# Two cross-attentions of a Perceiver block: context rows scaled later, eight early score tiles, and a reordered first prologue

### What is the reference?

```python
    def _L0_xattn_ref(x, context, Wq, Wk, Wv, Wo, bo):
        HEADS = 8
        DIM_HEAD = 64
        SCALE = DIM_HEAD ** (-0.5)
        B, Nq, _ = x.shape
        q = (x @ Wq).reshape(B, Nq, HEADS, DIM_HEAD)
        k = (context @ Wk).reshape(B, context.shape[1], HEADS, DIM_HEAD)
        v = (context @ Wv).reshape(B, context.shape[1], HEADS, DIM_HEAD)
        sim = jnp.einsum('bihd,bjhd->bhij', q, k) * SCALE
        attn = jax.nn.softmax(sim, axis=-1)
        out = jnp.einsum('bhij,bjhd->bihd', attn, v)
        out = out.reshape(B, Nq, HEADS * DIM_HEAD)
        return out @ Wo + bo

    def _L1_xattn_ref(x, latents, mask, ln_x_g, ln_x_b, ln_l_g, ln_l_b, qn_g, kn_g, Wq, Wkv, Wlkv, Wo, bo):
        DIM_IN, DIM_LAT, DIM_HEAD = (96, 128, 64)
        INNER = max(DIM_LAT, DIM_IN)
        HEADS = INNER // DIM_HEAD
        SCALE = DIM_HEAD ** (-0.5)
        RMS_EPS = 1e-08
        LN_EPS = 1e-05
        def layernorm(x, g, b):
            mu = jnp.mean(x, axis=-1, keepdims=True)
            var = jnp.mean((x - mu) ** 2, axis=-1, keepdims=True)
            return (x - mu) * jax.lax.rsqrt(var + LN_EPS) * g + b
        def rmsnorm(x, gamma):
            norm = jnp.sqrt(jnp.sum(x * x, axis=-1, keepdims=True)) * x.shape[-1] ** (-0.5)
            return x / jnp.maximum(norm, RMS_EPS) * gamma
        b, n, _ = x.shape
        m = latents.shape[1]
        xn = layernorm(x, ln_x_g, ln_x_b)
        ln = layernorm(latents, ln_l_g, ln_l_b)
        q = ln @ Wq.T
        kv = jnp.concatenate([xn @ Wkv.T, ln @ Wlkv.T], axis=1)
        k, v = (kv[..., :INNER], kv[..., INNER:])
        split_heads = lambda t: t.reshape(t.shape[0], t.shape[1], HEADS, DIM_HEAD).transpose(0, 2, 1, 3)
        q, k, v = (split_heads(q), split_heads(k), split_heads(v))
        qn = rmsnorm(q, qn_g) * SCALE
        kn = rmsnorm(k, kn_g)
        attn = jnp.einsum('bhid,bhjd->bhij', qn, kn)
        full_mask = jnp.pad(mask, ((0, 0), (0, m)), constant_values=True)
        attn = jnp.where(full_mask[:, None, None, :], attn, -jnp.finfo(attn.dtype).max)
        attn = jax.nn.softmax(attn, axis=-1)
        out = jnp.einsum('bhij,bhjd->bhid', attn, v)
        out = out.transpose(0, 2, 1, 3).reshape(b, m, INNER)
        return out @ Wo.T + bo
```

### Which lines change?

In the second cross-attention `scale_context(j)` now waits until the tree of maxima of batch j is done, and stands behind `key_recips(j + 1)`; `EARLY` goes from 4 to 8; the reciprocal of the sums of batch j - 2 is taken between the two halves of the scaling of batch j instead of at the end of the iteration before. In the first cross-attention eight matmuls on constants run while the inputs load, only the first block of rows is turned ahead of the first queries and the context's high part is cast right behind its normalisation, and the rough maxima of the first batch are taken in eight half tiles with a last step that joins the halves, in place of four whole ones.

```diff
--- before.py
+++ after.py
@@ -240,7 +240,7 @@
         probs = sb("probs", [P, SLOTS, HS])
         ph, pl = (sb(n, [P, SLOTS, HS], F32R) for n in ("probs_high", "probs_low"))
         mx, ident_r = sb("mx", [P, 2, 4], F32R), sb("ident_r", [P, P], F32R)
-        recip = sb("recip", [P, H])
+        recip, half_mx = sb("recip", [P, H]), sb("half_mx", [P, 4, 2])
 
         on = m.mq0[0:DC + 1]
 
@@ -303,7 +303,7 @@
                     reload_T(2 + b)
                     reload_nat(b, 2 + b)
 
-                rows_turned.wait(sp, 2)
+                rows_turned.wait(sp, 3)
                 for dst, src in m.loads[m.n_first_loads:]:
                     sp.dma_start(dst, src).then_inc(rest_loaded, 16)
                 with sp.Fori(2, PAIRS) as t:
@@ -329,11 +329,11 @@
                                            m.wo0[:, h, :], start=True, stop=True)
                 ins.then_inc(nv_made, 1)
 
-            def turn_rows(pe):
-                for t in range(PAIRS):
+            def turn_rows(pe, tiles):
+                for t in tiles:
                     rows_normed.wait(pe, t + 1)
                     ins = nc.tensor.transpose(ps[:, OB + t // 4, (t % 4) * P:(t % 4 + 1) * P], m.Y[:, t, :], m.ident[:])
-                    if t % 4 == 3:
+                    if t in (0, 3, 7):
                         ins.then_inc(rows_turned.sem, 1)
 
             def first_u(pe):
@@ -349,8 +349,10 @@
             def second_u(pe, h):
 
                 pe.wait_ge(u_copied, h + 1 if h >= 2 else h + 1)
+                if h == 0:
+                    xT_ready.wait(pe, 2)
                 if h == 2:
-                    xT_ready.wait(pe, 2)
+                    xT_ready.wait(pe, 3)
                 bank = SB + h % 2
                 nc.tensor.matmul(ps[0:DC, bank, 0:3 * P], m.mq0[:, h, 0:DC], m.xT[:, P:BANK], start=True, stop=True
                                  ).then_inc(u_made, 1)
@@ -366,9 +368,8 @@
                 if r == 0:
                     pe.wait_ge(ctxT_high, 2 * j + 2)
                     pe.wait_ge(u_high, j + 1)
-                if not (isinstance(j, int) and j == 0 and r == 0):
-                    pe.wait_ge(rough_used, 4 * j + r)
-                if r == 0 and not (isinstance(j, int) and j == 0):
+                pe.wait_ge(rough_used, 4 * j + r + 5)
+                if r == 0:
                     pe.wait_ge(maxrow_written, j)
                 for c in range(4):
 
@@ -378,9 +379,23 @@
                                            cTh[0:DC, b, lo:lo + n], start=True, stop=True)
                 ins.then_inc(rough_ready, 1)
 
+            def first_rough(pe, i):
+                r, half = divmod(i, 2)
+                if i == 0:
+                    pe.wait_ge(ctxT_high, 2)
+                    pe.wait_ge(u_high, 1)
+                if i >= 2:
+                    pe.wait_ge(rough_used, i - 1)
+                for c in range(2 * half, 2 * half + 2):
+                    lo = c * BANK if c < 3 else 3 * BANK - 1
+                    n = min(BANK, CTX - lo)
+                    ins = nc.tensor.matmul(ps[:, MAXB + c, 0:n], Uh[0:DC, 0, r * P:(r + 1) * P],
+                                           cTh[0:DC, 0, lo:lo + n], start=True, stop=True)
+                ins.then_inc(rough_ready, 1)
+
             def turn_max(pe, b, j):
 
-                pe.wait_ge(rough_used, 4 * j + 4)
+                pe.wait_ge(rough_used, 4 * j + 9)
                 for r in range(4):
                     ins = nc.tensor.matmul(ps[0:1, MAXB, r * P:(r + 1) * P], mx[:, b, r:r + 1], ident_r[:],
                                            start=True, stop=True)
@@ -455,14 +470,19 @@
             @block.tensor
             def _(pe):
                 pe.sem_inc(probs_used, REUSE)
+                pe.wait_ge(buffers_set, 3)
+                for _ in range(8):
+                    nc.tensor.matmul(ps[:, SB, 0:256], m.ones[0:1, 0:P], m.ones[0:1, 0:256], start=True, stop=True)
                 pe.wait_ge(x_loaded, 32)
                 fold_queries(pe)
-                turn_rows(pe)
+                turn_rows(pe, range(0, 1))
                 first_u(pe)
-                for r in range(4):
-                    rough(pe, 0, 0, r)
-                    second_u(pe, 2 * r)
-                    second_u(pe, 2 * r + 1)
+                turn_rows(pe, range(1, PAIRS))
+                for i in range(8):
+                    first_rough(pe, i)
+                    if i >= 1:
+                        second_u(pe, i - 1)
+                second_u(pe, 7)
                 fold_values(pe)
                 turn_max(pe, 0, 0)
                 pe.wait_ge(ones_set, 7)
@@ -541,11 +561,15 @@
                 act.wait_ge(mq_made, 1)
                 nc.scalar.copy(m.mq0[:, :, 0:DC], ps[:, 0:2, :].rearrange("p b (h d) -> p (b h) d", d=P)[:, :, 0:DC]
                                ).then_inc(mq_copied, 1)
-                for h in range(2):
-                    rows_turned.wait(act, h + 1)
-                    nc.scalar.copy(m.xT[:, h * BANK:(h + 1) * BANK], ps[:, OB + h, :]).then_inc(xT_ready.sem, 1)
+                def copy_rows(part, lo, hi):
+                    rows_turned.wait(act, part + 1)
+                    nc.scalar.copy(m.xT[:, lo * P:hi * P], ps[:, OB + lo // 4, lo % 4 * P:lo % 4 * P + (hi - lo) * P]
+                                   ).then_inc(xT_ready.sem, 1)
+                copy_rows(0, 0, 1)
                 for n in range(2):
                     scale_u(act, n)
+                copy_rows(1, 1, 4)
+                copy_rows(2, 4, 8)
                 act.wait_ge(nat_loaded[0], 32)
                 nc.scalar.copy(nh[:, 0, :, 0:DC], m.ctx_nat[:, 0, :, 0:DC]).then_inc(nat_high, 2)
                 for n in range(2, 10):
@@ -634,7 +658,7 @@
                 nc.vector.tensor_copy(cTh[0:DC, b, :], ctxT[:]).then_inc(ctxT_high, 2)
 
             def take_max(dve, b, j, r):
-                dve.wait_ge(rough_ready, 4 * j + r + 1)
+                dve.wait_ge(rough_ready, 4 * j + r + 5)
                 nc.vector.tensor_reduce(mx[:, b, r:r + 1],
                                         ps[:, MAXB:MAXB + 4, :].rearrange("p c n -> p (c n)")[:, 0:CTX + 1],
                                         axis=AX.X, op=ALU.max).then_inc(rough_used, 1)
@@ -716,19 +740,25 @@
                 for t in range(PAIRS):
                     V.tensor_scalar(m.Y[:, t, :], m.X[:, t, :], mv[:, t, 0:1], rstd[:, t:t + 1], ALU.subtract, ALU.mult
                                     ).then_inc(rows_normed.sem, 1)
-                split_T_high(dve, 0, 0)
+                    if t == 0:
+                        split_T_high(dve, 0, 0)
                 dve.wait_ge(u_copied, 2)
                 split_u_high(dve, 0, 0)
-                for r in range(4):
-                    take_max(dve, 0, 0, r)
-                    if r == 2:
-
-                        dve.wait_ge(vo_loaded, 48)
-                        V.tensor_tensor(m.X[:], m.X[:], m.bo0[:].unsqueeze(1).broadcast_to([P, PAIRS, D]), ALU.add
-                                        ).then_inc(x_steps, 1)
+                for i in range(8):
+                    dve.wait_ge(rough_ready, i + 1)
+                    r, half = divmod(i, 2)
+                    V.tensor_reduce(half_mx[:, r, half:half + 1],
+                                    ps[:, MAXB + 2 * half:MAXB + 2 * half + 2, :].rearrange("p c n -> p (c n)")[
+                                        :, 0:(2 * BANK, CTX + 1 - 2 * BANK)[half]],
+                                    axis=AX.X, op=ALU.max).then_inc(rough_used, 1)
+                dve.wait_ge(rough_used, 8)
+                V.tensor_tensor(mx[:, 0, :], half_mx[:, :, 0], half_mx[:, :, 1], ALU.max).then_inc(rough_used, 1)
                 write_max(dve, 0, 0)
                 split_u_high(dve, 1, 1)
                 split_T_high(dve, 1, 1)
+                dve.wait_ge(vo_loaded, 48)
+                V.tensor_tensor(m.X[:], m.X[:], m.bo0[:].unsqueeze(1).broadcast_to([P, PAIRS, D]), ALU.add
+                                ).then_inc(x_steps, 1)
                 by_pair(dve, dve_batch)
                 for g in range(len(GROUPS)):
                     add_output(dve, PAIRS - 1, g, LAST_BANKS[g])
@@ -736,7 +766,7 @@
                 lead.part(dve, 1)
                 lead.rows(dve, 1, 7, 8)
                 norm_steps.close(chain.n)
-    for tally, n in ((var_ready, 1), (rstd_ready, 1), (rows_normed, PAIRS), (rows_turned, 2), (xT_ready, 2)):
+    for tally, n in ((var_ready, 1), (rstd_ready, 1), (rows_normed, PAIRS), (rows_turned, 3), (xT_ready, 3)):
         tally.close(n)
     for n, count in (("scores_ready", KT * BATCHES), ("exps_ready", KT * BATCHES), ("output_copied", BATCHES),
                      ("reciprocal_ready", len(GROUPS) * PAIRS), ("y_ready", len(GROUPS) * PAIRS)):
@@ -1895,12 +1925,13 @@
                 pool.wait_ge(q_summed, 2)
                 G.tensor_tensor(lat_rec[:].rearrange("p t h -> p (t h)"), lat_n2[:].rearrange("p t h -> p (t h)"),
```

(15 more changed lines are left out.)

### What does the profiler show before the change?

One profiled execution on the slowest core, in us unless ns is written; L12 is line 12 of the kernel. 1 busy time (PEld: TensorE's weight loads), 2 busy tenths in 40 slices (PEclk: granted clock), 3 DMA queues, 4 the chain that ended last, 5 costly groups with the idle time before them and its releaser, 6 DMA issues. The chain is left out here.

```text
span 1142.6 us, 20679 instructions
## 1 busy us (share of the span) xinstructions
PE 1066.3 (93%) x7107; PEld 841.0 (74%) x7129; DVE 792.3 (69%) x1909; ACT 568.5 (50%) x988; POOL 599.1 (52%) x506
## 2 busy tenths in 40 slices
PE   5999999999999989799997999798998988999998
PEld 4667777777777757556665899678898875769897
DVE  5466777767777778589974889859889875841112
ACT  2577777777767645434452333354343423552431
POOL 5365777667766656347763144386565633521110
PEclk9899999999999999999997999899999999999999
DMA  6135123112321000042201243263443402001110
GB/s 141 44 83 150 44 57 72 43 43 46 78 48 44 1 1 1 1 104 50 64 2 37 50 99 84 60 151 79 98 122 97 110 1 57 1 1 38 38 37 19
DMA packets 115857, 65.56 MB, mean 57 GB/s; under 512 B 91356, under 2 KB 110920, under 8 KB 115784
## 3 DMA queue, kind: packets, MB, share of 16 engines
q1 hardware_dynamic: 115784, 64.62, 23.5%
HBM read 63.86 MB, written 0.52 MB: 56 GB/s over the span
## 5 line engine op out<-in xcount | busy, mean ns | idle before, releaser
L565 POOL TENSOR_TENSOR l_probs_low<-l_probs,l_probs_high 128x512 fp32r<-128x512 f32 x96 | 128.5, 1339 | 130.5 <-ACT l_probs L520 130.4
L519 ACT ACTIVATE l_probs_high<-ps 128x512 fp32r<-128x512 f32 (+1 forms) x208 | 125.0, 601 | 84.8 <-PE ps L400 83.6
L638 DVE TENSOR_REDUCE l_mx<-ps 128x1 fp32r<-128x1602 f32 x64 | 116.8, 1825 | 65.9 <-PE ps L377 65.9
L2591 DVE SCALAR_TENSOR_TENSOR X<-ps,gates,X 128x128 f32<-128x128 f32 x328 | 88.4, 345 | 105.6 <-PE ps L2462 105.4
L2519 ACT ACTIVATE e_hid<-ps,e_b 128x1024 f32<-128x1024 f32 x68 | 75.9, 1118 | 115.4 <-PE ps L2452 115.4
L666 DVE TENSOR_TENSOR l_probs_low<-l_probs,l_probs_high 128x512 fp32r<-128x512 f32 (+1 forms) x112 | 119.2, 1069 | 17.4 <-ACT l_probs L520 17.1
L2462 PEld LDWEIGHTS ps<-e_w,e_hid 128*128 128x128 f32 x1088 | 125.4, 192 | 5.4 <-ACT e_hid L2519 1.9
L2462 PE MATMUL ps<-e_w,e_hid 128*128 128x128 f32 x1088 | 127.1, 276 | 1.3 <-ACT e_hid L2519 1.3
L520 ACT ACTIVATE l_probs<-ps 128x512 f32<-128x512 f32 (+1 forms) x208 | 124.0, 596 | 0.0
L1882 POOL TENSOR_TENSOR l_krec<-l_n,nhalf 128x26 f32<-128x26 f32 x16 | 71.6, 4477 | 62.5 <-DVE l_n L2216 62.4
L398 PE MATMUL ps<-l_u_high,l_ctxT_high 97*128 97x512 f32 (+1 forms) x208 | 89.7, 431 | 1.3 <-issue 0.8
(11 more groups left out here) (376 smaller groups left out, 2442.3 us busy)
## 6 DMA issues: line engine op xcount, KB each, us to landing
l_ctxT<-in_ctxT SPq DMA_DIRECT2D x32, 600.4 KB, 4.8
ctx_nat<-in_ctx SPq DMA_DIRECT2D x16, 576.0 KB
l_ctx<-in_ctx SPq DMA_DIRECT2D x16, 576.0 KB
wide_context<-in_ctx SPq DMA_DIRECT2D x9, 576.0 KB
e_w<-in_w SPq DMA_DIRECT2D x18, 256.0 KB, 3.0
e_w<-in_w SPq DMA_DIRECT2D x64, 64.0 KB, 2.0
e_context<-in_ctx SPq DMA_DIRECT2D x7, 576.0 KB
X<-in_x SPq DMA_DIRECT2D x1, 512.0 KB, 3.9
```

The lines of the kernel that those rows point to most:

```text
L519: nc.scalar.activation(ph[0:r, s, :], score, ACT.Exp).then_inc(probs_high, 1)
L565: return nc.gpsimd.tensor_tensor(out, x, high, ALU.subtract)
L638: nc.vector.tensor_reduce(mx[:, b, r:r + 1], ps[:, MAXB:MAXB + 4, :].rearrange("p c n -> p (c n)")[:, 0:CTX + 1], axis=AX.X, op=ALU.max).t ...
L2591: V.scalar_tensor_tensor(out=m.X[:, tile, :], in0=ps[:, bank + tile // 4, (tile % 4) * P:(tile % 4 + 1) * P], scalar=m.gates[:, tile, e:e ...
```

### How long did it take before?

| what | value |
|---|---|
| median of 3 runs | 1145.72 us (1143.03 to 5933.81) |
| time of the profiled execution | 1144.43 us |
| span of the profiled execution | 1142.6 us |
| busy: PE, DVE, ACT, POOL | 93%, 69%, 50%, 52% |
| first cross-attention, prologue up to the first exact scores | 0 to 33.5 us |
| second cross-attention, from the first to the last context scaling on GpSimd | 760.9 to 924.2 us |
| 785 to 895 us: busy PE, DVE, ACT, POOL | 99.96, 96.87, 46.09, 65.18 us of 110 |
| granted TensorE clock, 18.6 to 33.5, 33.5 to 40 and 785 to 895 us | 1.00, 0.53, 1.00 |

### Faster or slower?

New time over old: 0.9937, so faster.

| | before | changed |
|---|---|---|
| median, us | 1143.70 (5 runs, 1143.03 to 5933.81) | 1137.25 (5 runs, 1134.24 to 1138.89) |
| ratio, 95% interval | | 0.9937 [0.9915, 0.9958] |
| profiled execution: time and span, us | 1144.43 and 1142.6 | 1138.76 and 1136.9 |
| start of the first exact scores, us | 33.5 | 31.4 |
| start of the last step of the tree of maxima, first and last batch, us | 767.5 to 938.1 | 767.0 to 931.2 |

What follows compares the result with a forecast made beforehand. In the second cross-attention VectorE and TensorE take turns, neither full, so the step from scores to maximum bounds the batch. 10 to 11 us there plus 4 to 5 us in the first prologue, about 15 us, gave 1131 us, range 1123 to 1140.

Steps and rivals of the forecast that it cites:

- the main mechanism: Second cross-attention: GpSimd's context scaling holds back the tree's first step; scaling behind the maximum removes up to 0.96 us a batch.
- The strongest way out: Second cross-attention: squared-key sums held back beside the scaling, up to 2.3 us on VectorE per batch; ends at about 1150 us.
- The ceiling: Second cross-attention: TensorE's idle time ahead of the turned maximum, 1.0 us per batch, caps the gain; 14 us over some 15 batches.
- The price of the late reciprocal: Second cross-attention: division ends about 1 us later, stalling TensorE about 0.5 us in every second batch, 7 times, 3.5 us.
- Eight early tiles: Second cross-attention: eight early score tiles only make room for the reciprocal, since the scaling's second half still awaits the last tile.
- The prologue term: First cross-attention's prologue: earlier query product, half tiles overlapping the waits for maxima, and early matmuls win 4 to 5 us.
- The early matmuls: First prologue: matmuls run early may bring the clock up sooner, worth perhaps another 1 us.
- The product: First prologue: the first pair's query product, taking 3.22 us, can start about 0.6 us earlier.
- The half tiles: First prologue: TensorE waits 1.22 us for each of three maxima, which half tiles overlap: 3.5 us.

### Why was the prediction right, and where it missed?

The forecast was 1131 us, 15 us less than before, with a range of 1123 to 1140. The kernel takes 1137.25 us, 6.4 us less than its comparison of 1143.7. The direction, the main mechanism and the range held; the gain was forecast more than twice too large.

**Main cause: the context scaling on GpSimd no longer holds up the tree of maxima.** The forecast read this from one pair of instructions: a tree step that starts 0.9 us behind the start of the context scaling takes 2.33 us and ends 1 us behind its end. This was right. The step takes 1.09 us in all 16 batches now; in the ten batches between 785 and 895 us its mean was 1.96 us before. With only this loop on GpSimd changed, the kernel before went from 1143.74 to 1133.48 us; with only this loop put back, the changed kernel went to 1144.47 us. No other part of the change makes it measurably faster. The Trainium skill says this in "SBUF — State Buffer", section "Who interferes with whom": a VectorE instruction with two SBUF inputs contends with a GpSimd instruction that reads SBUF, and whoever comes second waits for the other to finish. By that rule, the trace agrees: 2.33 us when issued beside the scaling, 1.09 us alone. The measurement limits it, though: a power function on GpSimd, 4.47 us long, did not hold up the same step (last section).

**The strongest way out, that the sums of squared keys would be held up in the tree's place, did not happen.** They run beside the scaling now and take 1.21 and 0.81 us, as before, the second issued in the middle of the scaling; with one input they are of another kind than the tree's steps. The same section has it that `tensor_reduce` never contends on this chip; the 1.21 and 0.81 us agree. Only the small clamp of the sums behind them, which has two SBUF inputs, grew, from 0.19 to 0.31 us.

**The ceiling was set too high.** The forecast took TensorE's mean wait of 1.0 us ahead of the turned maximum for some 15 batches: 14 us. But the batches are not alike. Those without the update of X held the tree up fully, and with the scaling moved alone their period fell from 11.39 to 10.14 us. In those with the update the tree starts later anyway, only 0.47 us of its first step was waiting (1.56 us instead of 1.09), and the period fell from 11.39 to 10.93 us. And in the first two batches and the last the step took its 1.09 us before as well. From the tree of the second batch to that of the sixteenth this makes 11.7 us, not 14. Ahead of that nothing is won: the first tree comes 0.8 us earlier, as the first context scaling no longer holds up the clamp of the sums (1.61 us before, 0.19 with the scaling moved), but the second starts at 778.23 us where it was 778.08.

**The price of the late reciprocal was found, and sized nearly right.** The forecast was 0.5 us in every second batch, 3.5 us in all. Measured were 0.60 us (a period of 10.93 us with the reciprocal at its old place, 11.53 with it moved), 4.2 us over the seven such batches up to the sixteenth tree. The chain is reciprocal, division, turn, projection, update of X, tree; VectorE waits 1.09 us for the projection instead of 0.49. Putting back the reciprocal alone took the changed kernel to 1132.82 us; its interval overlaps that of the changed kernel, so it is the periods that show the price, not the time. 11.7 less 4.2 leaves 7.5 us in this stage, where 10 to 11 were forecast.

**Eight early tiles win nothing, as forecast.** With the reciprocal at its old place the periods are 10.14 and 10.93 us with four of them and with eight. That they make room for the late reciprocal is not shown: no run has it with four.

**The prologue term missed.** Forecast were 4 to 5 us, in three parts. The early matmuls were to bring up the clock: the fold of the weights behind them took 3.70 us with and without them, and the first query product even 3.70 instead of 3.22. The product was to start 0.6 us earlier: it did, by 0.7, and lost most of it again in that longer time. The half tiles were to save 3.5 us, as three waits of 1.22 us; but those are waits of the weight load, and the matmul behind each waited only 0.57 us. The maxima were ready 2.8 us earlier (27.5 against 30.3 us), but the next step waits for the last query products, so that the exact scores start 2.1 us earlier. And even these did not show at the end: with the new prologue alone the kernel before took 1144.66 against 1144.92 us, ratio 0.9990 [0.9972, 1.0008], and with the old prologue the changed kernel took 1136.02 us. The first interval leaves at most 3.2 us, so the 4 to 5 us are excluded; whether some of the 2.1 us arrive stays open.

So two steps of this term failed: its size, 2.1 us where 4 to 5 were counted, and that a head start in the first stage was added to the end unchanged. In the changed kernel's trace 2.1 us of lead at 409 us had become a lag of 0.4 us at 625 us, in stages whose code was not touched, with a granted clock of 0.92 from 410 to 500 us where it was 0.98. Two kernels with the old prologue and two with the new one had 0.94 in that stretch, so the clock there differs from trace to trace for reasons that no run separated, and it is not shown that the earlier start brings it down. How much one drop can weigh shows in the trace of the changed kernel with the reciprocal put back. Its exact scores started 0.5 us later than the changed kernel's, but the clock stayed at 1.00 from 33 to 42 us, where the changed kernel had 0.50 (the lower level, 1.2 GHz) from 34 to 37 us, and at the end of the first cross-attention it was 1.6 us ahead, with the same code. The Trainium skill, in "TensorE: Matmul & The Clock Gate", section "The HAM clock gate", says that the moment at which the clock changes varies from run to run; the spread of the changed kernel's runs (1134.24 us with a mean clock of 0.982, 1138.89 us with 0.976) agrees with that.

### What carries over to other kernels?

When two engines take turns, look at each kind of iteration by itself: here a mean wait of 1.0 us stood for one kind that won 1.25 us, one that won 0.46 us and three batches that had nothing to win. A VectorE step with two SBUF inputs that takes longer beside a GpSimd instruction, and ends shortly behind it, is probably waiting for it; try to move GpSimd's work to where VectorE reduces, or has one of its inputs in PSUM, and check each small instruction that sits between two engines, as the 0.16 us reciprocal here, for who waits behind it. A few microseconds won in an early stage count only when the end of the kernel shows them, and one trace does not show it where the granted clock differs from trace to trace.

### What did the runs show of the hardware?

A GpSimd instruction does not always hold up VectorE for its whole length. In the kernel before, at the start of the second cross-attention, the power function of 26 elements runs 4.47 us on GpSimd, and the tree's first step, with two SBUF inputs, takes its 1.09 us in the middle of it:

```profile
...
763.27 4.47 POOL L1882 TENSOR_TENSOR l_krec<-l_n,nhalf 128x26 f32<-128x26 f32 x1
...
765.28 1.09 DVE L2238 TENSOR_TENSOR l_tops<-l_s 128x896 f32<-128x896 f32 x1
...
```

The multiplication of 1248 elements, 2.28 us, held the same step up until its end. The two differ in operation and in size, and no run separated these.

The multiplication held up other instructions with two SBUF inputs too, and not one with an input in PSUM. Two stretches of the kernel before: the clamp of the sums, 0.19 us in most batches (851.11 us), takes 1.61 us beside the first context scaling and ends at its end; the update of X, which reads PSUM, takes its 0.29 us in the middle of a scaling, while the tree's first step behind it takes 1.56 us:

```profile
...
760.87 2.28 POOL L1889 TENSOR_TENSOR l_ctx<-l_ctx,ctx_rstd 128x1248 f32<-128x1248 f32 x1
761.58 1.61 DVE L2216 TENSOR_TENSOR l_n<-l_n,l_floor 128x26 f32<-128x26 f32 x1
...
844.42 2.28 POOL L1889 TENSOR_TENSOR l_ctx<-l_ctx,ctx_rstd 128x1248 f32<-128x1248 f32 x1
...
845.88 0.29 DVE L2266 TENSOR_TENSOR X<-X,ps 128x128 f32<-128x128 f32 x1 [0.49 <-PE ps L1975]
846.09 1.56 DVE L2238 TENSOR_TENSOR l_tops<-l_s 128x896 f32<-128x896 f32 x1
...
```

At the start of the program the profile's granted clock did not tell TensorE's pace. It reads 1.00 from 1.4 to 8.6 us and from 8.7 to 12.4 us in the changed kernel. But the 16 entries of the eight early 256-column matmuls took 7.19 us, 0.45 us each, and the 16 entries of the 128-column query product 3.70 us, 0.23 us each, where 26 entries of 128 columns for the keys of the second cross-attention take 3.13 us, 0.12 us each. And 7.19 us of matmuls without a gap did not change the pace of the fold right behind them (3.70 us, as without them).
